# Order of the opening's loads, place of the scan's constants, and distance of the record loads in a four-layer image kernel

**Trace summary.** One profiled execution on the slowest core, in us unless ns is written; L12 is line 12 of the kernel. 1 busy time (PEld: TensorE's weight loads), 2 busy tenths in 40 slices (PEclk: granted clock), 3 DMA queues, 4 the chain that ended last, 5 costly groups with the idle time before them and its releaser, 6 DMA issues. The chain is left out here.

```text
span 5640.3 us, 144710 instructions
## 1 busy us (share of the span) xinstructions
PE 5236.2 (93%) x44534; PEld 4008.5 (71%) x44534; DVE 4165.7 (74%) x14714; ACT 2613.6 (46%) x7573; POOL 2684.5 (48%) x4382
## 2 busy tenths in 40 slices
PE   5999999999969999999999999997999997799999
PEld 2444444444448888888888888886888896699888
DVE  4766667656558888888888888886788888566665
ACT  0111111111146666666666666664555554454444
POOL 1444444444435655565556565662444444333332
PEclk8999999999959999999999999998999999899999
DMA  4434444333324444444444444443312121222121
GB/s 182 163 123 156 149 148 163 125 118 125 117 80 119 123 123 123 121 123 122 121 122 122 120 122 118 123 124 88 131 77 92 78 92 47 88 92 80 76 90 76
DMA packets 599465, 645.80 MB, mean 114 GB/s; under 512 B 172976, under 2 KB 503096, under 8 KB 587736
## 3 DMA queue, kind: packets, MB, share of 16 engines
q1 hardware_dynamic: 440712, 491.44, 27.4%
q10 hardware_dynamic: 157904, 144.22, 7.6%
HBM read 357.56 MB, written 278.00 MB: 113 GB/s over the span
## 5 line engine op out<-in xcount | busy, mean ns | idle before, releaser
L1613 PE MATMUL proj_ps<-proj_w_sb,proj_h 128*128 128x512 f32 x3072 | 1347.2, 596 | 0.0
L1613 PEld LDWEIGHTS proj_ps<-proj_w_sb,proj_h 128*128 128x128 f32 x3072 | 577.4, 190 | 743.4 <-issue 724.7
L1516 DVE SCALAR_TENSOR_TENSOR proj_lin<-proj_ps,proj_rstd,proj_wbias_sb 128x512 f32<-128x512 f32 x384 | 283.0, 746 | 496.9 <-PE proj_ps L1613 490.9
L1928 POOL TENSOR_TENSOR scan_b_step<-scan_core,scan_rate_last 128x128 f32<-128x128 f32 x512 | 325.3, 635 | 631.4 <-DVE scan_core L2188 631.4
L2397 PE MATMUL scan_ps_y<-scan_o_t,proj_wo_sb 128*128 128x128 f32 x4096 | 569.7, 282 | 2.1 <-ACT scan_o_t L2031 2.1
L2397 PEld LDWEIGHTS scan_ps_y<-scan_o_t,proj_wo_sb 128*128 128x128 f32 x4096 | 500.0, 192 | 32.6 <-ACT scan_o_t L2031 2.6
L1997 ACT ACTIVATE scan_square<-scan_ps_z 128x64 f32<-128x64 f32 x1024 | 219.9, 220 | 490.5 <-PE scan_ps_z L2316 464.3
L1431 POOL TENSOR_TENSOR proj_gk<-proj_rec,proj_gain_sb 128x256 f32<-128x256 f32 x256 | 181.4, 730 | 529.5 <-DVE proj_rec L1537 529.5
L1425 POOL TENSOR_TENSOR proj_by_cos<-proj_lin,proj_rope 128x512 f32<-128x512 f32 x256 | 335.4, 1324 | 164.8 <-DVE proj_lin L1516 123.1
L2328 PE MATMUL scan_ps_w<-scan_step,scan_record 64*128 64x128 f32 x4088 | 359.1, 296 | 9.0 <-DVE scan_step L2193 8.7
L1936 POOL TENSOR_TENSOR scan_b_sum<-scan_b_step,scan_b_sum 128x128 f32<-128x128 f32 x512 | 318.4, 622 | 46.5 <-POOL scan_b_step L1928 8.6
(11 more groups left out here) (326 smaller groups left out, 13269.3 us busy)
## 6 DMA issues: line engine op xcount, KB each, us to landing
scan_record<-records SPq DMA_DIRECT2D x258, 392.0 KB
records<-proj_rec ACTq DMA_DIRECT2D x256, 392.0 KB, 3.7
spectra<-fourier_spec SPq DMA_DIRECT2D x16, 2112.0 KB, 6.5
fourier_spec<-spectra SPq DMA_DIRECT2D x16, 2112.0 KB, 8.7
proj_h<-x SPq DMA_DIRECT2D x32, 1024.0 KB, 6.5
queries<-proj_q ACTq DMA_DIRECT2D x128, 256.0 KB, 3.7
gradients<-scan_stored SPq DMA_DIRECT2D x512, 64.0 KB
scan_q_in<-queries SPq DMA_DIRECT2D x128, 256.0 KB, 7.7
```

The lines of the kernel that those rows point to most:

```text
L1516: v.scalar_tensor_tensor(lin[q][:, n], ps[q][n][:], rstd[k][:, j:j + 1], T.wbias[:, n], ALU.mult, ALU.add).then_inc(lin_sb.sem, 1)
L1613: last = pe.matmul(ps[j % 2][n][:], h[k][:, ct, j * P:(j + 1) * P], T.w[:, n, ct], start=ct == 0, stop=ct == CT - 1)
L1928: v.tensor_tensor(b_step[g][:], core[g][:], rate_last[g][:, :, 2:3].broadcast_to([P, PB, HD]), ALU.mult).then_inc(b_step_sb[g].sem, 1)
```

**Old kernel.**

| | us |
|---|---|
| three runs | 5644.74, 5626.67, 5643.87 |
| median | 5643.87 |
| the profiled execution, its own time | 5642.43 |
| its span | 5640.3 |
| TensorE busy in the span | 5236.2 (93%) |
| VectorE busy | 4165.7 (74%) |
| opening | 0 to about 81 |
| projection | about 81 to 1552 |
| scan and read-out | about 1555 to 3850 |

**Computes.**

```python
x = x + layer0(group_norm(x))          # then two Fourier layers and a channel gate
def layer0(x):                         # tokens: 4 images x 4096, 8 heads of 64
    xn = layer_norm(x, ln_w, ln_b)
    q, k, v = rope(xn @ q_w.T), rope(xn @ k_w.T), xn @ v_w.T
    eta = max(1 / arange(1, 17) + tok_idx_delta, 0) * sigmoid(xn @ lr_w + lr_b) / 64
    def step((W, b), chunk):           # 256 chunks of 16 tokens, one after the other
        grad = grad_of_layer_norm_l2(k @ W + b, v - k, ttt_ln_w, ttt_ln_b)
        out = q + layer_norm(q @ W - eta * tril(q @ k.T) @ grad + b - tril(eta) @ grad)
        return (W - (eta_last * k).T @ grad, b - sum(eta_last * grad)), out
    return layer_norm(scan(step), post_w, post_b) @ o_w.T
```

**Change tried.** SyncE waits in the opening until the eight small loads have landed, and then issues weights and image tiles in turn. VectorE takes statistics and foldings in another order. The thirteen constants of the scan are loaded in the opening and worked on at the start of the projection's VectorE program; they live in a class `ScanConstants`, and the scan waits for its semaphore `made`. Record s + 3 is loaded in chunk s, in place of s + 2.

```diff
         @block.sync                                    # opening
-            for n in range(3):
-                sp.dma_start(T.w[:, n], d["wT"][n]).then_inc(w_in[n], 16)
-            for k in range(CT):
-                sp.dma_start(xb[k][:], x_view[k]).then_inc(x_in_sb[k], 16)
+            sp.wait_ge(small_in, 16 * small_loads)
+            for n in range(CT):
+                if n < 3:
+                    sp.dma_start(T.w[:, n], d["wT"][n]).then_inc(w_in[n], 16)
+                sp.dma_start(xb[n][:], x_view[n]).then_inc(x_in_sb[n], 16)
             sp.dma_start(T.wo[:], d["wT"][3]).then_inc(wo_in, 16)
         @block.scalar                                  # opening, behind the eight small loads
+            for dst, src in ((K.gain8, d["gain_rows"]), (K.heads, d["heads"]), (K.first, d["first"]), (K.w0_in, d["w0"]),
+                             (K.b0_in, d["b0"]), (K.pair_in, d["pairs"]), (K.masks_in, d["masks"]), (K.read_eps, d["eps"])):
+                act.dma_start(dst[:], src).then_inc(K.landed, 16)
+            for n in range(2):
+                act.dma_start(K.tok_in[:, n:n + 1], d["tok_rows"][n, CS - 1:CS].partition_broadcast(P)).then_inc(K.landed, 16)
+                act.dma_start(K.tok[:, n], d["tok_rows"][n].partition_broadcast(P)).then_inc(K.landed, 16)
+            act.dma_start(K.read_gain[:], d["ttt_rows"][0].partition_broadcast(P)).then_inc(K.landed, 16)
             act.wait_ge(var_made, 1)
         @block.vector                                  # opening
             statistics(0)
-            statistics(1)
             dve.wait_ge(lr_folded, 1)
...
             projection(0)
+            statistics(1)
+            projection(1)
             statistics(2)
             statistics(3)
...
             v.tensor_copy(moments[:, 0, :], chan[:, :, 0]).then_inc(moments_made, 1)
-            projection(1)
         @block.vector                                  # projection; the same lines leave the scan's block
             v.memset(zero[:], 0.0)
             v.memset(rec_sb[:], 0.0).then_inc(init.sem, 1)
             dve.wait_ge(init.sem, init.at(0, 1))
+            scan_constants()
             variance(0)
+            def scan_constants():
+                dve.wait_ge(K.landed, 16 * K.loads)
+                steps.then(dve, v.memset(K.eps[:], HD * 1e-6))
+                steps.then(dve, v.tensor_tensor(K.last[:], K.tok_in[:, 0:1], K.tok_in[:, 1:2], ALU.add))
...
+                dve.sem_inc(K.made, 1)
         @block.sync                                    # scan
-            for s in range(2):
+            for s in range(3):
                 load_record(s, s)
...
                     for g in range(GR):
-                        sp.wait_ge(state_ps[g].sem, state_ps[g].at(s, -1))
-                    load_record((c + 2) % RING, s + 2)
+                        sp.wait_ge(state_ps[g].sem, state_ps[g].at(s, 0))
+                    load_record((c + 3) % RING, s + 3)
         @block.tensor                                  # scan; GpSimd and ScalarE wait in the same way
-            pe.wait_ge(init, 1)
+            pe.wait_ge(K.made, 1)
```

More of the change, by code:

```diff
@@ L1067, in _, with opening @@
                       start=True, stop=True).then_inc(averaged, 1)
-def opening(nc, T, d, x_in, group_mean, gn_first):
+def opening(nc, T, K, d, x_in, group_mean, gn_first):
     x_view = x_in.rearrange("b (k c) h w -> (b k) c (h w)", c=P)
@@ L1216, in _, with project @@
             last.then_inc(wo_folded, 1)
-def project(nc, T, x_in, rope, group_mean, gn_now, rec, q_out, images=B, groups=TOK // 512):
+def project(nc, T, K, x_in, rope, group_mean, gn_now, rec, q_out, images=B, groups=TOK // 512):
     x_view = x_in.rearrange("b (k c) h w -> b c k (h w)", c=P)
@@ L1280, in project @@
         small_steps = sig("small_steps", 3)
+        steps = Steps(ctx, nc, "proj_steps")
         var_sb = sig("var_sb", 1)
@@ L1554, in body @@
                     image_moments(b)
+            def scan_constants():
+                dve.wait_ge(K.landed, 16 * K.loads)
+                steps.then(dve, v.memset(K.eps[:], HD * 1e-6))
+                steps.then(dve, v.tensor_tensor(K.last[:], K.tok_in[:, 0:1], K.tok_in[:, 1:2], ALU.add))
+                steps.then(dve, v.tensor_scalar(K.last[:], K.last[:], 0.0, 1.0 / 8, ALU.max, ALU.mult))
+                steps.then(dve, v.tensor_scalar(K.pair_last[:, 0:2], K.pair_in[:], K.last[:], None, ALU.mult))
+                steps.then(dve, v.tensor_copy(K.pair_last[:, 2:3], K.last[:]))
+                steps.then(dve, v.scalar_tensor_tensor(K.gain8[:], K.gain8[:], 8.0, K.gain8[:], ALU.mult, ALU.mult))
+                steps.then(dve, v.tensor_reduce(K.m0[:], K.w0_in[:], AX.X, ALU.add))
+                steps.then(dve, v.tensor_reduce(K.mb0[:], K.b0_in[:], AX.X, ALU.add))
+                for r in range(2):
+                    for b in range(B):
+                        steps.then(dve, v.scalar_tensor_tensor(K.w0[:, r, b], K.m0[:, 2 * r:2 * r + 2].unsqueeze(2).broadcast_to([P, 2, HD]),
+                                                               -1.0 / HD, K.w0_in[:, 2 * r:2 * r + 2], ALU.mult, ALU.add))
+                steps.then(dve, v.scalar_tensor_tensor(K.b0[:], K.mb0[:].broadcast_to([NH, HD]), -1.0 / HD, K.b0_in[:], ALU.mult, ALU.add))
+                steps.then(dve, v.tensor_tensor(K.tok[:, 0], K.tok[:, 0], K.tok[:, 1], ALU.add))
+                steps.then(dve, v.tensor_scalar(K.tok[:, 0], K.tok[:, 0], 0.0, 1.0 / 8, ALU.max, ALU.mult))
+                steps.then(dve, v.tensor_tensor(K.mask[:], K.masks_in[:, 0], K.tok[:, 0], ALU.mult))
+                steps.then(dve, v.scalar_tensor_tensor(K.mask[:], K.masks_in[:, 1], K.tok[:, 0, CS - 1:CS], K.mask[:], ALU.mult, ALU.add))
+                steps.then(dve, v.tensor_scalar(K.read_gain[:], K.read_gain[:], 8.0, None, ALU.mult))
+                steps.then(dve, v.tensor_reduce(K.of_n[:], K.heads[:].rearrange("p (a m) -> p m a", a=NH // 2)[:, 0:2], AX.X, ALU.add))
+                dve.sem_inc(K.made, 1)
             v.memset(zero[:], 0.0)
@@ L1620, in _, with scan_and_read @@
             loop(pe, body)
-def scan_and_read(nc, T, d, x_in, rec, q_in, grad, x_out, chan_stats):
+def scan_and_read(nc, T, K, d, x_in, rec, q_in, grad, x_out, chan_stats):
     GR = 2
@@ L1664, in scan_and_read @@
         b_snap = many("sum_snap", [P, PB, HP, HD], 2)
-        of_n = sb("of_n", [P, 2])
         zg = each("zg", [P, PB, HD])
@@ L1681, in scan_and_read @@
         square = sb("square", [P, GR, PB, HD])
-        gain8 = sb("gain8", [P, HD])
-        eps = sb("eps", [P, 1])
         spare = sb("spare", [P, 1])
[L1685 to L1696, removed]
         q_sb = [sb(f"q_in{q}", [P, B, NH, HD]) for q in range(2)]
@@ L1722, in scan_and_read @@
         stats6 = sb("stats6", [P, UNITS, SC, 6])
[L1723 to L1727, removed]
         ps_w = ps("ps_w", [P, 2, GR, PB, 2, HD])
@@ L1733, in scan_and_read @@
         ps_y = ps("ps_y", [P, CT, P])
-        landed = ctx.enter_context(semaphore(nc, "scan_landed"))
-        init = ctx.enter_context(semaphore(nc, "scan_init"))
         start_ps = ctx.enter_context(semaphore(nc, "scan_start_ps"))
@@ L1796, in scan_and_read @@
         block = ctx.enter_context(nc.Block())
-        loads = 13
         class Place:
@@ L1902, in _ @@
             for r in range(RING):
-                sp.wait_ge(rec_in[r].sem, rec_in[r].at(SC * 2 + (r < 2), 0))
+                sp.wait_ge(rec_in[r].sem, rec_in[r].at(SC * 2 + (r < 3), 0))
             for g in range(GR):
@@ L1912, in _ @@
             v = nc.gpsimd
-            pool.wait_ge(landed, 16 * loads)
+            pool.wait_ge(K.made, 1)
             pool.wait_ge(first_sb, 1)
@@ L1923, in gradients @@
                 v.tensor_tensor(rate_last[g][:], rate[g][:].unsqueeze(2).broadcast_to([P, PB, 3]),
-                                pair_last[:].unsqueeze(1).broadcast_to([P, PB, 3]), ALU.mult).then_inc(rate_sb[g].sem, 1)
+                                K.pair_last[:].unsqueeze(1).broadcast_to([P, PB, 3]), ALU.mult).then_inc(rate_sb[g].sem, 1)
                 pool.wait_ge(rate_sb[g].sem, rate_sb[g].at(s, 2))
@@ L1945, in gained @@
                 pool.wait_ge(zn_sb.sem, zn_sb.at(t, 0))
-                v.tensor_tensor(zgain[:], zo[:], read_gain[:].rearrange("p (h e) -> p h e", h=NH), ALU.mult).then_inc(zgain_sb.sem, 1)
+                v.tensor_tensor(zgain[:], zo[:], K.read_gain[:].rearrange("p (h e) -> p h e", h=NH), ALU.mult).then_inc(zgain_sb.sem, 1)
             def shifted(tile):
@@ L1999, in spread @@
                 act.wait_ge(ssq_sb[g].sem, ssq_sb[g].at(s, PB))
-                a.activation(std[g][:], ssq[g][:], ACT.Sqrt, bias=eps[:]).then_inc(std_sb[g].sem, 1)
+                a.activation(std[g][:], ssq[g][:], ACT.Sqrt, bias=K.eps[:]).then_inc(std_sb[g].sem, 1)
             def keys_out(at):
@@ L2006, in keys_out @@
                        ps_turn[:].rearrange("p b (a n) -> p (b a) n", a=HP)).then_inc(k_t_sb.sem, 1)
[L2008 to L2014, removed]
```

(57 more changed lines are left out.)

**Estimate beforehand.** Three stretches bound differently: VectorE waiting for small loads in the opening, PE for constants at the scan's start, PE for records in the scan. Savings 17 + 17 + 45 = 79 us, so 5644 becomes 5565 us, range 5530 to 5605.

**Outcome.** Run time went down by 2.2%.

The changed kernel takes 5512.08 us (median of four runs, 5508.89 to 5517.19) against 5641.42 us of the kernel before in the same session: ratio 0.9777, 95% interval 0.9757 to 0.9796.

The account below looks back on a forecast made before the run.

Parts of the forecast that it names:

- The scan: Scan: issuing each record one chunk earlier covers PE's 64.8 us of record waits; some 45 us counted as gained.
- the discount from 64.8 to 45 us: Scan: of 64.8 us of record waits only some 45 gained, as the recurrence through ScalarE and VectorE has little slack.
- The opening: Opening: with small loads first, last image tile lands near 44 us, scaling ends near 63 us; saving about 17 us.
- The scan's start: Scan's start: constants moved into the projection's first rows, costing nothing there; start near 1565, not 1582.57 us, saving about 17 us.
- The way to a slower kernel: Scan: earlier records collide with gradient loads in one queue; 128 tiles wait 0.9 us each, 115 us lost, 5680 us.

**Why the kernel became faster, and by more than was forecast.**

The main cause is the distance of the record loads. Put alone into the kernel before, they take it from 5635.06 to 5554.84 us (80.2); put back alone in the changed kernel, they cost 89.6 us (5512.08 to 5601.66, in two sessions between which the kernel before differs by 6.4 us). The other two parts, with the records as before, take 33.4 us off the kernel before (5635.06 to 5601.66), where 34 were forecast.

- **The scan: the step that failed, the discount from 64.8 to 45 us.** The prediction took 64.8 us of TensorE's waits for records from the rows of its matmuls, and counted "some 45 us of it as gained", since "the recurrence through ScalarE and VectorE has little slack". The scan became 94.6 us shorter. Three things were wrong with the 45.
  - *The discount.* Little came back: from about 8 us behind the first turned keys to the end of the scan, the matmuls' waits for VectorE's step are 13.5 us in the changed kernel, where they were 7.1, and those for ScalarE's copy of the state are 4.7 us, where they were 7.4. TensorE takes its matmuls in program order, and every wait for a record was time lost to the whole loop. Chunk by chunk, the 72 chunks from the seventeenth on in which the weight loads of the kernel before wait for a record took 68.7 us longer before than after.
  - *The row.* In the same 72 chunks TensorE's matmuls stood idle for 52.8 us and its weight loads for 66.6 us until records had landed. The weight loads' figure is the one that came back, nearly one for one. The matmul ahead of a wait is shown to end about 0.2 us later than the weight load ahead of it, so the matmuls' row hides about 0.2 us of each wait (3.58 against 3.77 us in the one that ended at 1661.22 us) and some short waits altogether (72 waits against 78 over the whole scan). The row to read was the first of these two, waits of weight loads in the scan of the kernel before:

```profile
PEld scan_ps_turn L2299 <- DMA scan_record<-records: 80.1, 78, 3.8
PEld scan_ps_z L2309 <- issue: 44.6, 152, 3.6
```

  - *The clock.* The record wait of 3.58 us, early in the scan, ended at 1661.22 us; for the next 20 us the granted clock was 0.51, the level of 1.2 GHz. It had been 1.00 from 1655 to 1660 us, where TensorE's matmuls were busy for 1.98 of the 5 us. Windows of the kernel before, to be held against 1.00 in the same chunk of the changed kernel:

```profile
1630.00:1661.00 31.00, 23.21 (x292) 16.08 (x292) 22.26 (x124) 15.53 (x58) 15.81 (x42) 0.61 0.33 95
1661.00:1681.00 20.00, 19.41 (x168) 15.48 (x168) 8.79 (x47) 8.10 (x28) 6.82 (x16) 0.51 0.25 80
1681.00:1707.00 26.00, 20.24 (x283) 15.99 (x283) 22.98 (x110) 13.77 (x50) 16.80 (x36) 0.87 0.36 104
```

  That chunk took 18.0 us in both kernels with records two ahead and 10.9 to 11.1 us in all three with records three ahead, the old start of the scan or the new. That the long wait itself brought the clock down was not tried by itself; that the slow chunk goes with the records is shown by both pairs. Of the 94.6 us, 80.1 are the weight loads' record waits. This chunk adds 6.9 us, of which the two chunks behind it, shorter before, take 2.8 back. Another 6.0 us are one chunk around 3430 to 3445 us, in which the mean granted clock of the kernel before was 0.61: it took 19.7 us there and 13.7 to 14.0 in the other four profiles, also with records two ahead, so it is not put down to the change. The remaining 4 us are spread over other chunks and were not traced.
- **The opening: the size nearly right, by another path.** Forecast were 17 us from letting the small loads land first, with the last image tile setting the end; it was 19.8 us. The small loads had landed at 7.81 us, not 11, and VectorE's own work, not the last tile, set the end: it came to that tile at 43.65 us, near the 44 us at which the forecast let the tile land, and did not wait for it. That two different paths gave nearly the same time is luck. With loads and VectorE order put back the first product came 20.7 us later and the kernel took 5536.23 us (24.2 more).
- **The scan's start: right, a little large.** Forecast were 17 us from taking the constants off the start; it was 15.8 us. The first keys come 7.3 us behind the issue of the first record, where the forecast left some 4.5 us; the profile names no releaser for that wait. That the constants cost the projection nothing held, with 1.66 us to spare.
- **The way to a slower kernel did not come.** Each tile of the read-out might have waited 0.9 us for its gradients, with the records a chunk earlier in the same queue. In the changed kernel's scan the 2048 matmuls that read them show no wait at all.

The page "Perfetto Trace Analysis" of the Trainium skill, section "Tensor Engine Instruction (MATMUL, LD_WEIGHTS)", says that the profiler estimates the end of a TensorE instruction and does not observe it. The trace agrees in that the matmuls' rows showed 52.8 us of waits where 68.7 us came back. The page "DMA: Bandwidth & Descriptors" of the Trainium skill, section "Rules for kernel authors", advises to issue a transfer early and to wait on its semaphore late. The trace agrees: the weight loads' waits for records, 80.1 us in 78 waits, shrink to a single one of 1.1 us.

**What to carry to other kernels.**

Where TensorE is busy almost all the time and waits for a load, take the wait as gained in full, as it was here, and read it from the weight loads; discount it only by waits that can be named and priced. A ring of four buffers whose loads are issued two steps ahead can hold a load issued three steps ahead, without more memory, if the slot was already free by then. A wait early in a stage is to be read together with the clock that TensorE is granted behind it: here one wait of 3.58 us stood ahead of a chunk that took 18.0 us in place of 11.1.

**What the runs showed of the hardware.**

The eight foldings of the scan's start matrices on VectorE took 2.58 us at the start of the scan and 5.96 us in the projection's first rows. Seven of the eight keep their 0.29 us; one takes 3.68 us. Timeline of the changed kernel, VectorE and GpSimd:

```profile
71.74 5.96 DVE L1580 SCALAR_TENSOR_TENSOR scan_w<-scan_m,scan_w_in 128x128 f32<-128x128 f32 x8
...
73.30 3.60 POOL L1424 TENSOR_TENSOR proj_sq<-proj_h 128x2048 f32<-128x2048 f32 x1 [72.84 <-ACT proj_h L1354]
```

GpSimd's squaring of 3.60 us runs inside that stretch, and one folding is longer by about as much; the squaring takes 3.60 us in the kernel before too, so it is VectorE that was held up. With the opening in its old order the two meet again, and the longest folding takes 3.57 us; where the constants are made at the scan's start, with GpSimd idle, none is longer than 0.293 us. The page "SBUF — State Buffer" of the Trainium skill, section "Who interferes with whom", says that an instruction of VectorE with two inputs in SBUF contends with a GpSimd instruction that reads SBUF, over a shared port pair that is an exclusive lock. The trace agrees, with 3.68 against 0.29 us. It cost nothing here, as VectorE waited for TensorE behind it.
